# Moving one copy on ScalarE and three small VectorE operations a step later in a two-layer graph attention

### What is the reference?

```python
def _L0_gnn_ref(h, adj, a):
    src, dst = h @ a[:64, 0], h @ a[64:, 0]
    e = src[:, None] + dst[None, :]
    e = jnp.where(e > 0, e, 0.01 * e)
    e = jnp.where(adj > 0, e, NEG_INF)
    return jax.nn.softmax(e, axis=1) @ h
# layer 1: the same on Wh = h @ W with slope 0.2, then elu
x = _layernorm(x + _L0_gnn_ref(x, adj, L0_gnn_a))
x = _layernorm(x + _L1_gnn_ref(x, adj, L1_gnn_W, L1_gnn_a))
```

### What was edited?

On ScalarE the copy of group eight's weight parts moves from behind the first supertile's last comparison to behind the second supertile's first. On VectorE, in the second supertile, `take_mean(0)` moves from step 0 to step 1, `sum_s(2, 4, 3)` from step 1 to step 2, and `find_limits(0)` (with its wait) from step 2 to step 3.

```diff
@@ ScalarE, body
-                        if k == KB - 1:
-                            keep_parts(0, k)
                         if k == 6:
                             exps_of_s(0, 0, 2)
+                    if layer == 0 and is_second(q) and k == 0:
+                        keep_parts(0, KB - 1)
                     if layer == 0 and is_second(q) and k == KB - 1:
                         exps_of_s(0, 2, NQ)
@@ VectorE, body
                     if layer == 0 and is_second(q):
-                        if k == 0:
+                        if k == 1:
                             take_mean(0)
                         if k == 2:
+                            sum_s(2, 4, 3)
+                        if k == 3:
                             dve.wait_ge(val_set, 2)
                             find_limits(0)
-                        if k == 1:
-                            sum_s(2, 4, 3)
```

### What does the profiler show before the change?

The page is one execution under the profiler, slowest core; times in us unless marked ns, Lnnn a source line. Parts: engine busy times, 40 slices in busy tenths (PEclk is TensorE's granted clock), DMA queues, the critical chain, the costliest instruction groups (busy, mean ns, idle before and its releaser), DMA issues.

```text
span 440.6 us, 11844 instructions
## 1 busy us (share of the span) xinstructions
PE 408.1 (93%) x4484; PEld 399.5 (91%) x4484; DVE 382.2 (87%) x682; ACT 382.9 (87%) x590; POOL 254.4 (58%) x293
## 2 busy tenths in 40 slices
PE   1599999999999999999999998999999999999980
PEld 1488889999999999999998898999999999999980
DVE  3789898899898998999889988679999999999963
ACT  3879796988969799779998989999999999999930
POOL 5523174572756637388294125659696969696831
PEclk9999999999999999999999999999999999999995
DMA  5999889989998999979510000000000000000000
GB/s 115 96 107 104 74 72 90 87 77 87 84 95 72 90 85 77 98 63 95 56 75 13 2 25 2 1 25 1 27 1 25 0 25 0 24 1 26 1 25 16
DMA packets 22766, 22.48 MB, mean 51 GB/s; under 512 B 1344, under 2 KB 22464, under 8 KB 22720
## 3 DMA queue, kind: packets, MB, share of 16 engines
q0 software_dynamic: 17424, 16.78, 44.3%
q1 hardware_dynamic: 4208, 4.05, 2.8%
q10 hardware_dynamic: 1088, 1.05, 0.7%
HBM read 69.30 MB, written 2.10 MB: 162 GB/s over the span
## 4 chain that ended last, share of the span: by engine, by line
PE 74%; DVE 12%; issue 5%; DMA 5%; POOL 1%; ACT 1%; DVEq 0%; POOLq 0%
PE acc L1222 66%; PE tb L1146 5%; DMA enc<-in_adj 3%; DVE neg L831 3%; DVE pos L842 2%; DMA mask_t<-in_x 1%; PE srcb L1156 1%; DVE mask_t L757 1%; DVE mask_t L814 1%; DVE split L814 1%; DVE wmov L820 1%; DVE scr L857 1%; ACT neg L670 1%; PE pg L1190 1%; DVE enc L814 1%
## 5 line engine op out<-in xcount | busy, mean ns | idle before, releaser
L1222 PE MATMUL acc<-wmov,pos 128*128 128x195 bf16 x2016 | 358.8, 249 | 5.0 <-DVE pos L842 3.8
L670 ACT ACTIVATE neg<-srcb,dcol 128x512 int8<-128x512 f32 x512 | 357.9, 988 | 3.4 <-PE acc L1222 3.2
L1222 PE MATMUL acc<-wmov,neg 128*128 128x195 bf16 x2016 | 358.9, 249 | 0.0
L1222 PEld LDWEIGHTS acc<-wmov,pos 128*128 128x128 fp8e4 x2016 | 199.1, 99 | 9.1 <-DVE pos L842 7.1
L1222 PEld LDWEIGHTS acc<-wmov,neg 128*128 128x128 fp8e4 x2016 | 198.1, 98 | 2.4 <-issue 1.3
L842 DVE TENSOR_TENSOR pos<-neg,mask_t 128x1024 uint16<-128x1024 uint16 x128 | 103.5, 809 | 14.1 <-PE acc L1222 0.9
L831 DVE TENSOR_TENSOR neg<-neg,mask_t 128x1024 uint16<-128x1024 uint16 x128 | 103.7, 811 | 11.6 <-ACT neg L670 9.1
L490 POOL DMA_DIRECT2D enc<-in_adj x31 | 24.7, 799 | 66.3 <-PE tb L1146 33.8
L757 DVE TENSOR_SCALAR mask_t<-tb 128x512 uint32<-128x512 uint32 (+1 forms) x64 | 43.9, 686 | 8.2 <-PE tb L1146 7.4
L1146 PE MATMUL tb<-ident,enc 128*128 128x128 f32 x256 | 39.8, 279 | 3.8 <-DMA enc<-in_adj 3.8
L742 DVE SCALAR_TENSOR_TENSOR odd<-mask_t,odd 128x1024 uint32<-128x1024 uint32 x32 | 38.8, 1212 | 0.0
(11 more groups left out here) (138 smaller groups left out, 297.8 us busy)
## 6 DMA issues: line engine op xcount, KB each, us to landing
enc<-in_adj POOLq DMA_DIRECT2D x31, 512.0 KB, 8.7
mask_t<-in_x ACTq DMA_DIRECT2D x4, 256.0 KB, 6.1
x_rows<-xout SPq DMA_DIRECT2D x8, 128.0 KB, 3.2
resid<-x_rows SPq DMA_DIRECT2D x8, 128.0 KB, 2.1
out<-xout SPq DMA_DIRECT2D x8, 128.0 KB, 1.7
wmov<-mask_t SPq DMA_DIRECT2D x2, 390.0 KB, 3.6
enc<-in_adj POOLq DMA_DIRECT2D x2, 256.0 KB, 8.7
resid<-in_a SPq DMA_DIRECT2D x1, 64.0 KB, 4.6
```

The source lines that it names most:

```text
L670: ins = nc.scalar.activation(neg[:, k % SR, :, b], srcb[:, q % 2, :], ACT.Sign, bias=dcol[:, layer, c:c + 1])
L1222: ins = nc.tensor.matmul(acc[t][:, side * WC:(side + 1) * WC], m[:, t * P:(t + 1) * P, b], wmov[:, c, side * WC:(side + 1) * WC], start=fi ...
```

### How fast was the old version?

| | |
|---|---|
| median of 3 runs | 439.06 us (438.39 to 439.65) |
| the profiled execution, its own time | 442.47 us |
| its span | 440.6 us |
| TensorE matmul, busy | 408.1 us (93%) |
| VectorE, busy | 382.2 us (87%) |
| ScalarE, busy | 382.9 us (87%) |
| GpSimd, busy | 254.4 us (58%) |
| TensorE products' share of the chain that ended last | 66% |

### What did the forecast say?

In the first two supertiles the bound passes from VectorE's pace (a chain through VectorE and ScalarE until 61.46 us) to TensorE's. 439.06 - 1.7 = 437.4 us at best, a few tenths allowed for the small margin: 437.5 us, 436.7 to 438.8.

### Faster or slower?

Run time stayed within half a per cent, down by 0.3%.

The changed kernel takes 437.56 us (median of 22 runs, 436.79 to 439.37) against 438.92 us of the kernel before in the same comparison: a ratio of 0.997, 95% interval 0.9958 to 0.9982, so 0.8 to 1.8 us less at 438.92.

The account below looks back on a forecast made before the run.

Parts of the forecast that it names:

- the likeliest outcome: Whole kernel: faster by over 0.3%, chance 0.56.
- the second, a time within 0.3%: Whole kernel: time within 0.3% of the kernel before, chance 0.37.
- The size, 1.7 us: First to second supertile: TensorE idles 1.70 of 8.21 us beyond two steps (6.42) and a matmul (0.09); this is saved.
- The copy isn't missed: First supertile's end: group eight's copy ends near 49.5 us, before the last step's products, whose positive mask ends about 49.9.
- VectorE's gain from earlier signs, 1.17 us: Second supertile, step 0: ScalarE compares first, ending near 48.4 instead of 51.67, so VectorE's masking loses 1.17 us idle.
- small margin at step 2: Second supertile, step 2: mask ready by about 59.5 us, TensorE arriving near 59.75; a few tenths allowed for it.
- The account of step 2's masks: Second supertile, step 2: masks gain only 1.17 us plus the sum of s, about the mean's length (0.68 us).
- The way to the other side: Second supertile: moved operations meet GpSimd's epilogue, masks miss steps 2 to 4, TensorE waits thrice about 1 us: 440.4 us.
- more than a microsecond ahead: Second supertile, steps after step 2: they had over a microsecond to spare before the change.
- The layer change would shift whole: Layer change, bound by VectorE after the same matmuls: expected to shift whole with the earlier gain.

### Why was the prediction right?

It forecast 437.5 us, within 436.7 to 438.8, faster by over 0.3% as the likeliest outcome. The median is 437.56 us, a ratio of 0.997 (0.9958 to 0.9982). The gain is clear of zero; since the interval lies on both sides of 0.3%, the runs don't decide between the likeliest outcome and the second, a time within 0.3%.

**The cause.** TensorE stood still three times between the first supertile's last products and the second's third step, for 0.47, 1.00 and 0.25 us, together 1.7 us; after the change it doesn't wait there at all. This stage of the trace, from TensorE's transposes in step 6 of the first supertile to those in step 2 of the second, fell from 14.56 us to 12.82 in two profiled executions of the changed kernel. Both parts of the change take part. With the copy moved alone the stage took 13.50 us; with VectorE's small operations moved alone, 13.65. The first wait, for the accumulators' sums, goes by the copy alone; the third, for step 2's masks, by the moves alone; the second, for step 1's masks, takes both: 0.41 us of it are left with the copy alone, 0.35 with the moves alone. That among VectorE's operations the mean's move shortens the second wait and the sum's the third is read from their order; the three were not moved one by one. Alone the parts save 1.06 and 0.91 us, more together than the 1.74 of both, since TensorE can't gain more than it waited.

**The size, 1.7 us: right.** It came from TensorE's idle time alone: 8.21 us from the last matmul of the first supertile to the third step of the second, less 6.51 of work. The trace gave back 1.74. In the medians 1.36 us are seen (438.92 less 437.56), and 1.5 in a second comparison; both intervals hold 1.7, and what the runs leave open between the two figures is scatter, in which the stretch ahead of the stage alone differs by 3 us from one profiled execution to another (45.32 to 48.30).

**The copy isn't missed: right, with more room than thought.** The prediction had it ready 0.4 us ahead of the last masks it is used with. It ended at 46.83 us in the changed kernel (start 45.75, 1.08 us long), and the last step's products, the first that need it, started at 47.71, 16 matmuls behind the transposes of 45.89: 0.88 us.

```profile
47.71 0.24 PE L1222 MATMUL acc<-wmov,pos 128*128 128x195 bf16 x1
```

With the copy one comparison further on TensorE lost 2.00 us to waiting for it, and the kernel took 439.6 us, a ratio of 1.0001 to the kernel before.

**VectorE's gain from earlier signs, 1.17 us: right, if a little less.** From the transposes of the first supertile's last step to the end of the accumulators' sums VectorE took 4.16 us before (51.51 to 55.67) and 3.09 after (49.10 to 52.19), 1.07 less. With the mean gone from ahead of them, step 1's masks came 1.72 us sooner, counted in the same way (6.44 and 4.72 us), where the prediction had 1.85. That was enough, and it was the tightest place of the stage: masks ready at 53.82, products at 54.12. The prediction saw its small margin at step 2.

**The account of step 2's masks: too small.** The prediction gave them the 1.17 us of the earlier signs and the sum of s, 0.67 us, that no longer stands ahead of them: about 1.85 us in all, and a margin of 0.25 us to TensorE's products. The margin was 0.86 us (masks ready at 56.46, products at 57.32), in part by luck. From the end of the accumulators' sums to the end of these masks VectorE took 5.73 us before (55.67 to 61.40) and 4.27 after (52.19 to 56.46): the moves brought 1.46 us and not 0.67. What was left out is that the masks no longer begin behind GpSimd's operations on 256 elements: 0.73 and 0.69 us each where they were 1.09 and 1.03. That overlap is read from the timelines of kernels with and without the moves; no run took GpSimd's work away to test it. It didn't change the total: without it some 0.16 of the 0.86 us of margin would be left, by an estimate from these rows. The Trainium skill, "GPSIMD Engine Reference", section "Key points", says that GpSimd shares its SBUF interfaces with VectorE, with contention for VectorE's instructions in a 2-port perf mode or with two SBUF inputs; the masks have two SBUF inputs, and their 1.09 against 0.73 us agrees.

**The way to the other side did not come about.** It had mean, sum and limits, each a step later, meet GpSimd's epilogue and delay the masks of steps 2 to 4. The moves took step 2's masks out of that epilogue's way. Step 3's did meet it: the second of them took 1.25 us, where the kernel before had 0.92. But there VectorE was more than a microsecond ahead, as forecast: step 3's masks ended at 59.88 us, and TensorE's products began at 60.96.

**The layer change would shift whole: right.** From step 2 of the second supertile to the end of the span it is 377.74 us before and 377.59 after, and 377.4 to 377.7 in the other profiled executions.

### What carries over to other kernels?

An instruction that waits in an in-order queue holds up all that stands behind it: look whether the next one needs what it waits for, and swap them as far as the waiting one's consumer has room, which the trace gives as its end against the consumer's start. Here one comparison further saved TensorE's wait, and two brought a new one of 2.00 us. What such a swap can be worth is the idle time of the engine that bounds the stage, counted between two of its own instructions and not the idle time of the engine that is swapped (2.27 us on ScalarE, 1.7 us on TensorE); and two parts that shorten the same wait don't add.

### What did the runs show of the hardware?

The same masking instruction on VectorE took 0.68 to 0.69 us undisturbed, and 1.03 to 1.09 us where it began behind one of GpSimd's operations on 256 elements per partition. Not every overlap costs it that. In the changed kernel's timeline of VectorE and GpSimd a mask began 0.18 us ahead of such an operation and took its 0.68 us; the GpSimd operation took 0.99, where it took 0.62 in the kernel before, begun ahead of the mask. A later mask that began about as GpSimd's operation did took 1.25 us:

```profile
52.10 0.68 DVE L831 TENSOR_TENSOR neg<-neg,mask_t 128x1024 uint16<-128x1024 uint16 x1
52.28 0.99 POOL L345 TENSOR_TENSOR scr<-scr,acol 128x260 f32<-128x260 f32 x1 [1.54 <-DVE scr L857]
58.63 1.25 DVE L842 TENSOR_TENSOR pos<-neg,mask_t 128x1024 uint16<-128x1024 uint16 x1
58.69 0.63 POOL L374 TENSOR_TENSOR scr<-scr,small 128x256 f32<-128x256 f32 x1
```

In most of these rows the one that began second is the longer; no run was made to test this as a rule. So a small operation's place in VectorE's queue may matter less by its own 0.6 us than by what the instructions behind it then coincide with.

The two profiled executions, before and after, differ by 2.41 us ahead of the stage, where both kernels do the same work. Their matmuls of 195 columns changed pace at different moments. The timeline of TensorE in the kernel before:

```profile
27.24 0.37 PE L1222 MATMUL acc<-wmov,pos 128*128 128x195 bf16 x1
27.41 0.30 PE L1222 MATMUL acc<-wmov,neg 128*128 128x195 bf16 x1
27.54 0.25 PE L1222 MATMUL acc<-wmov,pos 128*128 128x195 bf16 x1
27.63 0.25 PE L1222 MATMUL acc<-wmov,neg 128*128 128x195 bf16 x1
```

and in the changed kernel:

```profile
20.56 0.37 PE L1222 MATMUL acc<-wmov,neg 128*128 128x195 bf16 x1
...
23.22 0.25 PE L1222 MATMUL acc<-wmov,pos 128*128 128x195 bf16 x1
23.30 0.25 PE L1222 MATMUL acc<-wmov,neg 128*128 128x195 bf16 x1
```

The pitch falls from 0.163 us (195 columns at 1.2 a nanosecond, TensorE's lower level of 1.2 GHz) to 0.087 us (2.24 a nanosecond, near the upper level of 2.4 GHz), at 27.4 us in one and by 23.2 us in the other; the profile shows a granted clock of 1.00 for both stretches. Before the pitch fell TensorE had waited for the adjacency, 2.29 and 1.05 us in the one, 2.11 and 0.81 us in the other. Some four microseconds more at about half the pace are worth, by estimate, about 2 us, which is the size of the difference ahead of the stage. In the four other profiled executions the pace had doubled by 22.5 to 24.5 us, and the stretch ahead of the stage took 45.3 to 46.3 us, longest where the pace rose last. What decides the moment from one execution to the next stays open; a difference between two single profiled executions of this kernel can hold 2 us of it, so stages are compared and not spans.
